# The causal mask ahead of the row maxima: added by VectorE in PSUM instead of by TensorE matmuls

**Trace summary.** How to read it: one execution, slowest core, us unless ns; L and a number is a source line. 1 busy time by engine, 2 the same in 40 slices (tenths; PEclk the granted TensorE clock), 3 DMA queues, 4 the chain that set the end, 5 groups by cost and what they waited for, 6 DMA issues and landing times. The chain is left out here.

```text
span 1691.2 us, 25756 instructions
## 1 busy us (share of the span) xinstructions
PE 1365.6 (81%) x9453; PEld 638.6 (38%) x9453; DVE 1164.7 (69%) x1750; ACT 975.0 (58%) x2016; POOL 520.0 (31%) x696
## 2 busy tenths in 40 slices
PE   2389979888987988889998899988999999720775
PEld 1144444444443443333333333333333333220675
DVE  4467766875776577868897788867888887030575
ACT  0045665664565564567776677756777777600443
POOL 2224233424445251422004130222300030017587
PEclk9579999998998998899999999999999999955898
DMA  2231221312232231223132221012212000039331
GB/s 78 85 91 64 78 75 55 115 58 72 92 101 66 67 99 51 77 86 140 35 132 90 77 89 39 29 50 88 78 39 66 28 26 16 28 109 352 101 99 49
DMA packets 66121, 133.96 MB, mean 79 GB/s; under 512 B 7643, under 2 KB 42878, under 8 KB 61616
## 3 DMA queue, kind: packets, MB, share of 16 engines
q1 hardware_dynamic: 62672, 123.95, 23.7%
q0 software_dynamic: 3328, 8.41, 1.4%
HBM read 80.28 MB, written 59.28 MB: 83 GB/s over the span
## 5 line engine op out<-in xcount | busy, mean ns | idle before, releaser
L784 DVE TENSOR_REDUCE NM<-slot 128x2 f32<-128x1024 f32 (+2 forms) x896 | 953.5, 1106 | 277.4 <-PE slot L559 174.6
L751 ACT ACTIVATE PT<-stb 128x512 f32<-128x512 f32 x1664 | 863.7, 582 | 435.9 <-PE stb L661 434.0
L661 PE MATMUL stb<-QALL,KALL 64*128 64x512 f32 (+3 forms) x1792 | 587.8, 429 | 9.9 <-ACT PT L751 8.8
L559 PE MATMUL slot<-KALL,QALL 62*128 62x512 f32 (+3 forms) x1792 | 469.9, 461 | 119.5 <-DVE NM L784 88.1
L634 PE MATMUL OB<-PT,VG 128*32 128x512 f32 (+3 forms) x3584 | 447.7, 579 | 14.6 <-POOL PT L942 13.9
L661 PEld LDWEIGHTS stb<-QALL,KALL 64*128 64x128 f32 x1792 | 281.9, 191 | 305.6 <-ACT PT L751 238.1
L559 PEld LDWEIGHTS slot<-KALL,QALL 62*128 62x128 f32 x1792 | 209.8, 192 | 345.4 <-DVE NM L784 223.3
L903 POOL TENSOR_SCALAR NMP<-NM 128x16 fp32r<-128x16 f32 x64 | 13.1, 205 | 523.0 <-DVE NM L792 362.5
L942 POOL TENSOR_SCALAR_AFFINE_SELECT PT<-PT 128x512 f32<-128x512 f32 x128 | 79.7, 638 | 221.7 <-ACT PT L751 221.7
L634 PEld LDWEIGHTS OB<-PT,VG 128*32 128x32 f32 x3584 | 75.1, 110 | 142.6 <-issue 115.6
L566 PE MATMUL slot<-MASKS,IDB 64*128 64x128 bf16 (+1 forms) x1024 | 88.2, 218 | 0.0
(11 more groups left out here) (113 smaller groups left out, 936.5 us busy)
## 6 DMA issues: line engine op xcount, KB each, us to landing
KALL<-k_scratch SPq DMA_DIRECT2D x64, 256.0 KB
QALL<-q_scratch SPq DMA_DIRECT2D x128, 128.0 KB
heads_scratch<-OT SPq DMA_DIRECT2D x32, 512.0 KB, 2.8
q_scratch<-parts SPq DMA_DIRECT2D x32, 256.0 KB
sorted_scratch<-in_no_token SPq DMA_DIRECT2D x8, 962.5 KB
XS<-sorted_scratch SPq DMA_DIRECT2D x40, 192.5 KB, 2.4
k_scratch<-parts SPq DMA_DIRECT2D x14, 512.0 KB
NUM<-heads_scratch SPq DMA_DIRECT2D x8, 512.0 KB, 5.1
```

The costliest lines, as they stand in the source:

```text
L559: last = nc.tensor.matmul(slot(it)[:, HALF * s:HALF * s + keys], QALL[lo:lo + MROW, g, qt // 4, pp, qt % 4 * P:(qt % 4 + 1) * P], KALL[lo: ...
L661: last = nc.tensor.matmul(o[:, col:col + HALF - off], KALL[lo:lo + KROWS, g, pp, kt * P:(kt + 1) * P], QALL[lo:lo + KROWS, g, half, pp, of ...
L751: nc.scalar.activation(PT[:, n % 2, j, 0:width_of(pieces)], stb[:, m % 3, 0:width_of(pieces)], ACT.Exp, scale=SCALE).then_inc(exp_done[n % ...
L784: emptied(nc.vector.tensor_reduce(NM[:, half, c // HALF, at::8], slot(it)[:].rearrange("p (s k) -> p s k", s=2)[:, :, 0:keys], AX.X, ALU.m ...
```

**Timings so far.**

| what | value |
|---|---|
| median of 3 runs | 1694.66 us (1691.27 to 1697.32) |
| profiled execution, own time | 1692.89 us |
| span of that execution | 1691.2 us |
| PE / DVE / ACT / POOL busy in the span | 1365.6 / 1164.7 / 975.0 / 520.0 us |
| PEld (weight loads, beside PE) | 638.6 us |

**Computes.**

```python
attn = jnp.einsum('bhqd,bhkd->bhqk', q, k) / math.sqrt(dk)
causal = jnp.triu(jnp.full((T, T), -jnp.inf, dtype=attn.dtype), k=1)
attn = jax.nn.softmax(attn + causal, axis=-1)
scores = jnp.einsum('bhqk,bhkd->bhqd', attn, v)
```

**Modification.** VectorE adds a 128 x 128 bf16 tile of zeros and minus 3e38, the same for both heads, to the diagonal block of the slot in place, waits for that add through a semaphore, and then reduces the slot as before. The four matmuls per diagonal unit, their identity and their masks are gone, and with them eight small loads and one cast at the start; one load of the new tile is added. The plan is the same.

```diff
--- before.py
+++ after.py
@@ -308,9 +308,7 @@
         parts = sb("parts", [P, NPART, T], F32R, att)
         ROT = sb("ROT", [P, 2, T], F32, att)
         VST = sb("VST", [P, NT, C], F32, att)
-        IDF2 = sb("IDF2", [P, 2, P], F32, att)
-        IDB2 = sb("IDB2", [P, 2, P], BF16, att)
-        MASKS = sb("MASKS", [P, 2, 2, P], BF16, att)
+        FUTURE = sb("FUTURE", [P, P], BF16, att)
         KRB = sb("KRB", [NPART, T], BF16, att)
         KRR = sb("KRR", [NPART, T], F32R, att)
         NM = sb("NM", [P, 2, 2, 16], F32, att)
@@ -322,8 +320,7 @@
         AT = sb("AT", [P, T], F32, att)
 
         late_loads = [(KRB[:], key_rows[MROW - STACK:, 0:T])]
-        late_loads += [(MASKS[RG * s:RG * (s + 1), :, n], masks[RG * n:RG * (n + 1)]) for s in range(2) for n in range(2)]
-        late_loads += [(IDF2[RG * s:RG * (s + 1), n], consts[RG * n:RG * (n + 1), 0:P]) for s in range(2) for n in range(2)]
+        late_loads += [(FUTURE[:], masks[:, 0])]
         row_fills = [(KALL[RG * s + MROW:RG * s + KROWS].rearrange("p g h t -> p (g h) t").bitcast(F32),
                       KRR[:].bitcast(F32).unsqueeze(1).to_broadcast([NPART, 2 * G, T])) for s in range(2)]
         loads = [(CONST[:], consts), (ROT[:], tables), (BIAS[:], biases.unsqueeze(0).to_broadcast([P, 6 * C + E]))]
@@ -351,7 +348,6 @@
                 nc.vector.memset(epsilon[:], EPS).then_inc(s_init, 1)
                 dve.wait_ge(s_late, 16 * len(late_loads))
                 nc.vector.tensor_copy(KRR[:], KRB[:]).then_inc(s_rows, 1)
-                nc.vector.tensor_copy(IDB2[:], IDF2[:]).then_inc(s_init, 1)
 
             @block.tensor
             def _(pe):
@@ -552,20 +548,11 @@
 
                         pe.wait_ge(stack_in[g], STACK_IN * (i + 1))
                     wait_slot_free(pe, it)
-                    at = qt * P - c
-                    masked = causal and 0 <= at < keys
                     for s in range(2):
                         lo = RG * s
                         last = nc.tensor.matmul(slot(it)[:, HALF * s:HALF * s + keys],
                                                 QALL[lo:lo + MROW, g, qt // 4, pp, qt % 4 * P:(qt % 4 + 1) * P],
-                                                KALL[lo:lo + MROW, g, pp, c:c + keys], start=True, stop=not masked)
-                    if masked:
-                        for n in range(2):
-                            for s in range(2):
-                                lo, skip = RG * s, RG * n
-                                last = nc.tensor.matmul(slot(it)[:, HALF * s + at + skip:HALF * s + at + P],
-                                                        IDB2[lo:lo + RG, n], MASKS[lo:lo + RG, 0, n, skip:],
-                                                        start=False, stop=n == 1)
+                                                KALL[lo:lo + MROW, g, pp, c:c + keys], start=True, stop=True)
                     last.then_inc(slot_full[slot_use[it] % 2], 1)
 
                 def do_turn(it):
@@ -780,6 +767,10 @@
 
                             dve.wait_ge(max_split, 2 * (s - 1) + half + 1)
                         wait_slot_full(dve, it)
+                        diagonal = qt * P - c
+                        if layer == 1 and 0 <= diagonal < keys:
+                            own = slot(it)[:].rearrange("p (s k) -> p s k", s=2)[:, :, diagonal:diagonal + P]
+                            link(nc.vector.tensor_tensor(own, own, FUTURE[:].unsqueeze(1).to_broadcast([P, 2, P]), ALU.add))
                         at = pp * 4 + qt % 4
                         emptied(nc.vector.tensor_reduce(NM[:, half, c // HALF, at::8],
                                                         slot(it)[:].rearrange("p (s k) -> p s k", s=2)[:, :, 0:keys],
```

**Effect.** The kernel now needs 4.6% more time.

| | before | after |
|---|---|---|
| median | 1695.99 us (4 runs, 1691.27 to 1697.98) | 1775.87 us (4 runs, 1763.58 to 1777.92) |
| ratio | | 1.046, 95% interval 1.0407 to 1.0513 |
| span of the profiled execution | 1691.2 us | 1774.9 us |
| granted clock, mean | 0.923 | 0.877 |

The kernel is slower by about 80 us, 4.6%. The forecast was 1,706 us, with a range that ended at 1,745.

The account below looks back on a forecast made before the run. The prediction took TensorE to set the causal layer's pace, with VectorE's idle time absorbing most of the adds. TensorE's waits +38 us less 26 us of removed matmuls gave about +12 us: 1,706 us, range 1,678 to 1,745.

Parts of the forecast that it names:

- The pace: Causal layer: TensorE (busy 590 of 690 us) sets the pace; most of VectorE's addition goes into its 175 us idle.
- The price of the add: VectorE, causal layer: 256 adds at 419 ns, as the same-size reduction, so 107 us, with hand-over some 120 us.
- TensorE's waits: Causal layer: TensorE's waits for VectorE's reductions ahead of its score matmuls grow from 47 to about 85 us, +38.
- The clock: Causal layer: the prediction has no term for a change of TensorE's granted clock.
- The gain on TensorE: Causal layer: without 1,024 mask matmuls, 256 diagonal units at 0.1 us give back about 26 us of TensorE.
- The bursts: Causal layer: the 64 shortest units grow from 419 ns to about 0.9 us on VectorE and come in bursts.
- The slot held longer: Causal layer: the loop of two score slots becomes longer by some 0.4 us for each diagonal unit.
- The strongest other way: Causal layer: adds fit wholly into VectorE's idle time, TensorE keeps its 26 us: 1,669 us; chance of faster 0.28.

**Why the prediction was wrong.**

The main cause of the outcome: the 256 adds put 109 us more on VectorE in the causal layer, and about three quarters of it lengthen the kernel. With the mask left out altogether the kernel takes 1692.8 us, with the add 1775.9 us, and with the add and the mask matmuls both 1766.0 us. TensorE now waits longer for VectorE (92 us ahead of its score matmuls, 47 before), and its clock is granted at the lower level more often (249 us of the causal layer, 72 before), so that the work between the waits is slower too.

**The pace (missed).** The prediction had TensorE set the pace and took VectorE's 175 us of idle time as room for most of the add, because the second layer runs with VectorE at 82% without stopping TensorE. Little of the room could be used: an add of two elements per partition (161 ns) already cost 27 us of time for 41 us of VectorE's, and the remaining 68 us cost 57. At the upper clock level VectorE was busy 84% of the 481 us and TensorE 79%, where it had been 73% and 86%, so at full clock VectorE had become the busier engine, and in one such stretch it was busy 15.36 of 16.60 us. The mean of 75% over the layer (550 of 730 us) mixes this with the lower level, where TensorE was busy 90% and VectorE 59%. Why 82% left TensorE undisturbed in the second layer and 84% did not here is open; that the units there are all alike may be the reason, but no run shows it.

**The price of the add (right).** 419 ns and 107 us were taken from the reduction of the same size; the add took 425 ns and 108.8 us.

**TensorE's waits (right in size, wrong in worth).** The waits ahead of the score matmuls were forecast to grow from 47 to about 85 us; they grew to 92. But 38 us of waits were priced at 38 us of time, and 45 us came with 80.

**The clock (missing from the sum).** This term was put at nothing, and it is about half of the loss. The causal layer spent 72 us at the lower level before and 249 after (granted clock 0.94 and 0.83). At the upper level 1.34 transposed-score matmuls per us began before the change and 1.27 after it; at the lower level 50 in 72 us and 216 in 249 us. So the lower level cost some 34 us before (72 less 50 / 1.34) and 79 us after (249 less 216 / 1.27), 45 us more, and the slower pace at the upper level accounts for the other 37 of the layer's 82 us; both are estimates. What is shown is this: with some 50 us of useless matmuls put where TensorE waits, the time at the lower level fell to 144 us and the kernel became 25 us faster, 1750.4 us. The Trainium skill, "TensorE: Matmul & The Clock Gate", section "HAM oscillation — how this bites in real kernels", describes a kernel whose TensorE loses its clock in its waits for DMA and starts each stretch of work cold. This case agrees only in part: the work behind the waits runs at the lower clock here too, but the waits are for VectorE and mostly short. In the case shown the clock falls at 425.8 us with no wait of TensorE above 0.81 us beside it and with TensorE busy 84% of the stretch before.

**The gain on TensorE (missed).** Removing the mask matmuls was credited with 26 us, from the 0.1 us that they pushed the next matmul back. Removed alone, with no add, they brought 0.8 us, and the interval of the ratio (0.9946 to 1.002) leaves at most 9. The time at the lower clock level rose from 72 to 104 us without them, and with the add in place from 160 to 249 us. That the lost clock ate a part of the gain is likely, but not shown.

**The bursts (minor).** With the plan told of the add's cost the kernel took 1765.2 us against 1775.9 us, with intervals that overlap, so uneven spreading wasn't the main part. **The slot held longer:** with no mask and a VectorE instruction of the same shape put behind the slot's release, the kernel took 1766.7 us, 74 us more than with no mask alone, so it is chiefly VectorE's load, and less the hold of the slot.

The strongest other way, 1,669 us with all adds in idle time and TensorE's 26 us kept, was wrong in both halves: about three quarters of the adds' time was added to the kernel's, and removing the matmuls brought 0.8 us.

**What to carry to other kernels.**

Before work is moved to an engine with idle time, split its busy share by the level of the granted clock and add the new work to the share at the upper level: VectorE was at 70% over the layer before the change, but at 73% at the upper level and 50% at the lower, and with the adds it was at 84% at the upper and 59% at the lower, and busier than TensorE at the upper one. Price a wait of TensorE above its length where the profile shows the clock moving between its levels: 45 us more of waits came with 80 us more of time here. Look also at what work removed from TensorE does to its clock. And a matmul that overlaps its neighbours should be credited with little until a run without it has shown what it holds.

**What the runs showed of the hardware.**

A VectorE add in place in PSUM took 161 ns for 128x2 elements and 425 ns for 128x256, so the first 161 ns are nearly all fixed. The same form on a tile in SBUF, with a product in place of the sum, took 410 to 418 ns while GpSimd did nothing and up to 4,579 ns while it worked, 510 ns in the mean. In the kernel with the add TensorE's clock fell at 425.8 us with no wait of the engine above 0.81 us beside it, and it was back at the upper level at 436.1 us. Adding 240 matmuls without use to that kernel made it 25 us faster. With the add in place, taking the 1,024 mask matmuls out raised the time at the lower level from 160 to 249 us.
